# Graph network, first layer: the merge of node parts in one piece or in seven

### What does this kernel compute?

```python
# x: 6250 nodes x 64; src, dst: 206250 edges, sorted by dst
scores = jnp.einsum('ehd,ehd->eh', q[dst], k[src]) / jnp.sqrt(jnp.float32(Dh))
m = jax.ops.segment_max(scores, dst, num_segments=n_nodes)
ex = jnp.exp(scores - m[dst])
denom = jax.ops.segment_sum(ex, dst, num_segments=n_nodes)
alpha = ex / (denom[dst] + 1e-09)
agg = jax.ops.segment_sum(alpha[:, :, None] * v[src], dst, num_segments=N)
return agg.reshape(N, D) @ Wo
x = _layernorm(x + that, axis=-1)          # then three more layers
```

### Which lines change?

The backward scan, the subtraction, the exponential, the spreading matmul, the scaling, the sum and the transposes work in seven pieces of the line: six of 512 parts and, at its end, one of 160. The forward scan stays in one piece. The pieces go from the last to the first. The summing scan now runs backwards, so that the first part of a node holds its sum; the comparison that marks the parts with an index in bounds looks the other way accordingly. A piece's scans begin at the first element of the piece after it, which carries the running value over. The rows that are scattered lie in the buffer `onehot` in place of `big`, and the scatters go in the order of the pieces. VectorE's order is: the backward scan of a piece, the subtraction of the piece after it, the scaling and sum of the piece two after it.

```diff
--- before.py
+++ after.py
@@ -204,6 +204,7 @@
         parts_in = sem("parts_in")
         parts_ps = sem("parts_ps")
         parts_act = sem("parts_act")
+        parts_rows = sem("parts_rows")
         parts_out = sem("parts_out")
         parts_back = sem("parts_back")
         code_ps = sem("code_ps")
@@ -285,7 +286,7 @@
         line_c = part_line_in[0:H, 0:PARTS + 1]
         line_m = work[0:H, 0:PARTS]
         assert PARTS <= 8 * GROUP * D
-        part_rows = big[:, 0:PART_TILES * A].rearrange("p (c f) -> p c f", f=A)
+        part_rows = onehot[:].rearrange("p u k e -> p (u k e)")[:, 0:PART_TILES * A].rearrange("p (c f) -> p c f", f=A)
         node_parts = big[:, PART_TILES * A:PART_TILES * A + NODE_TILES * A].rearrange("p (t f) -> p t f", f=A)
 
         W = NODE_TILES * D
@@ -406,6 +407,26 @@
         norms += [(name, i) for name in ("attend", "gin") for i in range(CHUNKS)]
         nth = {key: n + 1 for n, key in enumerate(norms)}
 
+        pieces = list(range(LINE_BANKS))[::-1]
+        assert LINE_BANKS == PART_BANKS
+        chain = ["forward", ("backward", pieces[0])]
+        exps_and_rows = ["line"]
+        for b in pieces:
+            chain += [("backward", b - 1), ("less", b)] if b else [("less", b)]
+            exps_and_rows.append(("exp", b))
+            if b < pieces[0]:
+                chain += [("scaled", b + 1), ("summed", b + 1)]
+            if b + 2 <= pieces[0]:
+                exps_and_rows.append(("rows", b + 2))
+        chain += [("scaled", 0), ("summed", 0)]
+        exps_and_rows += [("rows", 1), ("rows", 0)]
+        nth_chain = {key: n + 1 for n, key in enumerate(chain)}
+        nth_act = {key: n + 1 for n, key in enumerate(exps_and_rows)}
+
+        def piece(b, more=0):
+
+            return slice(512 * b, min(512 * (b + 1) + more, PARTS))
+
         def last_of(name):
 
             return nth[name, CHUNKS - 1]
@@ -823,13 +844,24 @@
                 last = nc.scalar.copy(line_a.rearrange("h (g k w) -> h g k w", k=GROUP, w=2)[:, :, k, :],
                                       banks(k)[0:H, 0:2 * GROUPS].rearrange("h (g w) -> h g w", w=2))
             last.then_inc(parts_act, 1)
-            act.wait_ge(parts, 4)
-            nc.scalar.activation(line_m, line_m, ACT.Exp, scale=-1.0).then_inc(parts_act, 1)
-            for b in range(PART_BANKS):
+
+            def weight(b):
+
+                act.wait_ge(parts_chain, nth_chain["less", b])
+                nc.scalar.activation(line_m[:, piece(b)], line_m[:, piece(b)], ACT.Exp, scale=-1.0).then_inc(parts_act, 1)
+
+            def put_rows(b):
+
                 n = min(PART_TILES - 4 * b, 4)
-                act.wait_ge(parts_ps, GROUP + LINE_BANKS + b + 1)
+                act.wait_ge(parts_rows, pieces.index(b) + 1)
                 nc.scalar.copy(part_rows[:, 4 * b:4 * b + n, :], banks(b).rearrange("p (c f) -> p c f", f=P)[:, 0:n, 0:A]
                                ).then_inc(parts_act, 1)
+            for b in pieces:
+                weight(b)
+                if b + 2 <= pieces[0]:
+                    put_rows(b + 2)
+            put_rows(1)
+            put_rows(0)
 
         def mix_out_act(act):
 
@@ -1128,17 +1160,26 @@
             for k in range(GROUP):
                 nc.tensor.matmul(banks(k)[0:H, 0:2 * GROUPS], ident[0:H * GROUP, k:H * GROUP:GROUP],
                                  part_max.rearrange("p g w -> p (g w)"), start=True, stop=True).then_inc(parts_ps, 1)
-            pe.wait_ge(parts_act, 2)
             pe.wait_ge(A0["score_ps"], GROUPS)
-            for b in range(LINE_BANKS):
-                n = min(PARTS - 512 * b, 512)
-                nc.tensor.matmul(banks(b)[0:A, 0:n], head_rows[:], line_m[:, 512 * b:512 * b + n], start=True, stop=True
-                                 ).then_inc(parts_ps, 1)
-            pe.wait_ge(parts, 6)
-            for c in range(PART_TILES):
-                last = nc.tensor.transpose(banks(c // 4)[:, c % 4 * P:(c % 4 + 1) * P], part_t[:, c * P:(c + 1) * P], ident[:])
-                if c % 4 == 3 or c == PART_TILES - 1:
-                    last.then_inc(parts_ps, 1)
+
+            def spread(b):
+
+                pe.wait_ge(parts_act, nth_act["exp", b])
+                n = piece(b).stop - piece(b).start
+                nc.tensor.matmul(banks(b)[0:A, 0:n], head_rows[:], line_m[:, piece(b)], start=True, stop=True).then_inc(parts_ps, 1)
+
+            def turn_rows(b):
+
+                pe.wait_ge(parts_chain, nth_chain["summed", max(b - 1, 0)])
+                for c in range(4 * b, min(4 * (b + 1), PART_TILES)):
+                    last = nc.tensor.transpose(banks(b)[:, c % 4 * P:(c % 4 + 1) * P], part_t[:, c * P:(c + 1) * P], ident[:])
+                last.then_inc(parts_rows, 1)
+            for b in pieces:
+                spread(b)
+                if b + 2 <= pieces[0]:
+                    turn_rows(b + 2)
+            turn_rows(1)
+            turn_rows(0)
 
         def turn_chunk_sums(pe, i, O, freed):
 
@@ -1183,7 +1224,7 @@
                     last = nc.tensor.matmul(chunk_v[1][:, t, :], chunk_l[:, t * P:(t + 1) * P], w_2n[:], start=True, stop=True)
                 last.then_inc(K1["proj_ps"], 1)
 
-            pe.wait_ge(parts_act, 2 + PART_BANKS)
+            pe.wait_ge(parts_act, len(exps_and_rows))
             turn_chunk_sums(pe, 0, O0, O0["whole"])
             turn_chunk_sums(pe, 1, O0, O0["whole"])
             pe.wait_ge(parts_out, 16 * PART_TILES)
@@ -1579,20 +1620,39 @@
             dve.wait_ge(parts, 2)
             dve.wait_ge(parts_act, 1)
             nc.vector.tensor_tensor_scan(line_m, line_c[:, 0:PARTS], line_a, -BIG, ALU.add, ALU.max).then_inc(parts_chain, 1)
-            dve.wait_ge(parts_chain, 1)
-            nc.vector.tensor_tensor_scan(line_m[:, ::-1], line_c[:, 1:PARTS + 1][:, ::-1], line_m[:, ::-1], -BIG,
-                                         ALU.add, ALU.max).then_inc(parts, 1)
-            dve.wait_ge(parts, 3)
-            nc.vector.tensor_tensor(line_m, line_m, line_a, ALU.subtract).then_inc(parts, 1)
-            for b in range(LINE_BANKS):
-                dve.wait_ge(parts_ps, GROUP + b + 1)
-                n = min(PARTS - 512 * b, 512)
-                to = part_t[0:A, 512 * b:512 * b + n]
-                last = nc.vector.tensor_tensor(to, to, banks(b)[0:A, 0:n], ALU.mult)
-            last.then_inc(parts, 1)
-            dve.wait_ge(parts, 5)
-            nc.vector.tensor_tensor_scan(part_t[0:A, 0:PARTS], same[0:A, 0:PARTS], part_t[0:A, 0:PARTS], 0.0,
-                                         ALU.mult, ALU.add).then_inc(parts, 1)
+
+            def backward(b):
+
+                at = piece(b, 1)
+                after = "forward" if b == pieces[0] else ("backward", b + 1)
+                dve.wait_ge(parts_chain, nth_chain[after])
+                nc.vector.tensor_tensor_scan(line_m[:, at][:, ::-1], line_c[:, at.start + 1:at.stop + 1][:, ::-1], line_m[:, at][:, ::-1],
+                                             -BIG, ALU.add, ALU.max).then_inc(parts_chain, 1)
+
+            def less(b):
+
+                dve.wait_ge(parts_chain, nth_chain["backward", max(b - 1, 0)])
+                nc.vector.tensor_tensor(line_m[:, piece(b)], line_m[:, piece(b)], line_a[:, piece(b)], ALU.subtract).then_inc(parts_chain, 1)
+
+            def sum_up(b):
+
+                dve.wait_ge(parts_ps, GROUP + pieces.index(b) + 1)
+                at = piece(b)
+                to = part_t[0:A, at]
+                nc.vector.tensor_tensor(to, to, banks(b)[0:A, 0:at.stop - at.start], ALU.mult).then_inc(parts_chain, 1)
+                dve.wait_ge(parts_chain, nth_chain["scaled", b])
+                at = piece(b, 1)
+                to = part_t[0:A, at]
+                nc.vector.tensor_tensor_scan(to[:, ::-1], same[0:A, at.start + 1:at.stop + 1][:, ::-1], to[:, ::-1], 0.0,
+                                             ALU.mult, ALU.add).then_inc(parts_chain, 1)
+            backward(pieces[0])
+            for b in pieces:
+                if b:
+                    backward(b - 1)
+                less(b)
+                if b < pieces[0]:
+                    sum_up(b + 1)
+            sum_up(0)
 
         def gated_dve(dve, regs):
             dve.wait_ge(zeroed, 2)
@@ -1792,7 +1852,7 @@
             sp.wait_ge(lines_out, LINES_OUT)
             sp.dma_start(starts[:], start_line.rearrange("c p -> (c p)").rearrange("(a n) -> a n", a=1)).then_inc(starts_in, 16)
             for n in range(2):
-                sp.dma_start(nat_parts[:, n, :], part_line[0, P + n:P + n + PART_TILES * P].rearrange("(c e) -> c e", e=P)
+                sp.dma_start(nat_parts[:, n, :], part_line[0, P - n:P - n + PART_TILES * P].rearrange("(c e) -> c e", e=P)
                              ).then_inc(starts_in, 16)
             sp.wait_ge(graph_cast, 5)
             sp.dma_start(cut_tiles.rearrange("(c p) e -> p c e", p=P), nat_cuts).then_inc(cuts_out, 16)
@@ -1849,8 +1909,8 @@
             pool.wait_ge(graph_out, 2)
```

(6 more changed lines are left out.)

### Where does the old version spend its time?

The page is one execution under the profiler, slowest core; times in us unless marked ns, Lnnn a source line. Parts: engine busy times, 40 slices in busy tenths (PEclk is TensorE's granted clock), DMA queues, the critical chain, the costliest instruction groups (busy, mean ns, idle before and its releaser), DMA issues.

```text
span 10028.3 us, 208528 instructions
## 1 busy us (share of the span) xinstructions
PE 7740.5 (77%) x62918; PEld 6951.9 (69%) x62918; DVE 6910.1 (69%) x17234; ACT 3073.6 (31%) x3970; POOL 7185.3 (72%) x7644
## 2 busy tenths in 40 slices
PE   6777777757888888767777777688888878888887
PEld 5676676645666666666666666577777767777776
DVE  5777777756777777766666666777777767767767
ACT  2222222212111111131111111355555545555554
POOL 5777777754777777657777777577777767777775
PEclk7777777768999999978888888899999989999998
DMA  5333333312222222234444444211111111111111
GB/s 117 80 80 79 80 80 80 79 46 40 47 47 46 48 46 46 40 93 104 104 103 104 104 104 103 65 37 37 35 37 37 35 36 37 35 38 38 35 38 31
DMA packets 1227576, 619.22 MB, mean 62 GB/s; under 512 B 1067729, under 2 KB 1096355, under 8 KB 1226676
## 3 DMA queue, kind: packets, MB, share of 16 engines
q0 software_dynamic: 241248, 352.27, 16.2%
q1 hardware_dynamic: 985556, 257.15, 11.6%
HBM read 587.74 MB, written 24.85 MB: 61 GB/s over the span
## 4 chain that ended last, share of the span: by engine, by line
POOL 63%; issue 24%; PE 5%; DVE 4%; DMA 3%; ACT 1%; DVEq 0%; SPq 0%; ACTq 0%; POOLq 0%
POOL work L728 26%; POOL work L703 23%; POOL work L680 14%; PE psum L1068 1%; DMA work<-kv_table,src_idx 1%; PE psum L1388 1%; DVE big L1433 0%; ACT big L806 0%; PE psum L1089 0%; PE psum L1019 0%; PE psum L996 0%; DMA work<-x_table,src_idx 0%; DVE big L1487 0%; PE psum L1042 0%; DVE psum L1513 0%
## 5 line engine op out<-in xcount | busy, mean ns | idle before, releaser
L728 POOL DMA_INDIRECT work<-kv_table,src_idx x3224 | 3042.1, 944 | 1120.1 <-issue 1019.2
L1487 DVE TENSOR_TENSOR acc<-acc,psum 64x128 f32 (+1 forms) x4040 | 1135.7, 281 | 1065.1 <-PE psum L1068 833.5
L680 POOL DMA_INDIRECT work<-xt_table,src_idx x1487 | 1408.5, 947 | 491.2 <-issue 452.3
L1388 PE MATMUL psum<-big 128*128 128x192 bf16 x18918 | 1680.1, 251 | 1.1 <-issue 0.9
L1388 PEld LDWEIGHTS psum<-big 128*128 128x128 bf16 x18918 | 1594.0, 100 | 86.9 <-issue 80.0
L703 POOL DMA_INDIRECT work<-y_table,src_idx x1387 | 1319.9, 952 | 429.4 <-issue 420.3
L703 POOL DMA_INDIRECT work<-x_table,src_idx x1387 | 1314.1, 947 | 432.9 <-issue 419.0
L1068 PE MATMUL psum<-onehot,work 128*64 128x128 f32 x6464 | 924.2, 304 | 544.1 <-DMA work<-x_table,src_idx 191.4
L1469 DVE TENSOR_TENSOR onehot<-psum,dst_rel 128x1024 f32<-128x1024 f32 x1010 | 1224.2, 1212 | 116.9 <-issue 66.2
L1068 PEld LDWEIGHTS psum<-onehot,work 128*64 128x64 f32 x6464 | 815.7, 154 | 626.3 <-issue 419.5
L1487 DVE TENSOR_TENSOR big<-big,psum 64x128 f32 (+1 forms) x4040 | 1136.5, 281 | 28.4 <-DVE acc L1487 25.1
(11 more groups left out here) (254 smaller groups left out, 9699.7 us busy)
## 6 DMA issues: line engine op xcount, KB each, us to landing
work<-q_table SPq DMA_DIRECT2D x3232, 32.0 KB
work<-kv_table,src_idx POOLq DMA_INDIRECT x3224
edge_in<-in_edge_attr_dram SPq DMA_DIRECT2D x201, 256.0 KB
onehot_t<-code_line SPq DMA_DIRECT2D x50, 576.0 KB
edge_in<-in_edge_attr_dram SPq DMA_DIRECT2D x201, 128.0 KB
work<-xt_table,src_idx POOLq DMA_INDIRECT x1487
work<-x_table,src_idx POOLq DMA_INDIRECT x1387
work<-y_table,src_idx POOLq DMA_INDIRECT x1387
```

Source lines behind the costliest of these rows:

```text
L680: pool.indirect_dma_start(gin_rows[:, g % 4, k, :], None, xt_table, bass.IndirectOffsetOnAxis(src_idx[:, t:t + 1], 0)).then_inc(row_gather ...
L728: pool.indirect_dma_start(gathered_rows(u, width)[:, k, :], None, table, bass.IndirectOffsetOnAxis(src_idx[:, t:t + 1], 0)).then_inc(C["ga ...
L1388: mm = nc.tensor.matmul(dense_ps[:, q // 2, q % 2, :], slot(t, s)[:, q * P:(q + 1) * P], parts_of[:, t, :], start=False, stop=t == BLOCKS ...
L1487: nc.vector.tensor_tensor(to, to, of(k)[0:width, 0:P], ALU.add).then_inc(C["added"], 1)
```

### What were the times without the change?

| what | value |
|---|---|
| median of three runs (lowest, highest) | 10043.68 us (10041.58, 10048.95) |
| profiled execution: its time, its span | 10030.15 us, 10028.3 us |
| busy: PE, VectorE, ScalarE, GpSimd | 77%, 69%, 31%, 72% |
| merge: first scan starts, last scatter starts | 2183.18, 2256.57 us |
| forward scan L1581, backward scan L1583, summing scan L1594 | 6.88, 6.88, 6.89 us |
| ScalarE copy of four turned tiles, L831 | 0.39 us |
| last scatter lands, after its start | 2.1 us |
| read back of `node_parts`, from issue to landing | 10.65 us |

### What was expected?

The prediction took a serial chain through all engines, then GpSimd's 26 scatters, as the bound. Starting the scatters early, less one pause, was to save 21.7 us, giving 10022 us, range 10011 to 10030.

### Faster or slower?

New time over old: 0.9981, so close to no change.

| | before | after |
|---|---|---|
| median of the timed runs (lowest, highest; runs) | 10041.81 us (10032.18, 10051.63; 22) | 10021.30 us (10011.86, 10029.53; 22) |
| ratio, 95% interval | | 0.9981 (0.9975 to 0.9987) |
| profiled execution: its time, its span (us) | 10030.15, 10028.3 | 10021.99, 10020.1 |
| busy: PE, VectorE, ScalarE, GpSimd | 77%, 69%, 31%, 72% | 77%, 69%, 31%, 72% |
| first scan starts (us into the span) | 2183.18 | 2184.19 |

The kernel became 20.5 us faster by the medians, 0.19% by the ratio; the interval of the ratio, 13 to 25 us, has 0.2% inside it. The stretch of the change shows the difference sharply: from the first scan to the first use of the parts it went from 86.22 to 65.97 us, 20.25 us less.

A forecast was written before the change was run, and what follows sets the result against it.

The forecast's parts named there:

- The saving: Over the merge: last scatter starts at 2234.9 against 2256.57, 21.7 us less, with landing and read back unchanged.
- What bounds the stretch: In the merge: one serial chain through all engines while GpSimd idles; once begun, its 26 scatters of 1.28 us are the bound.
- the next bound: VectorE's chain in the merge, 3.9 us a 512-part piece, against 5.1 us for GpSimd's four scatters.
- When the scatters begin: After the forward scan: four backward scans, three subtractions, two sums, about 8.7 us; first scatter starts near 2201.3.
- When the scatters resume behind the first, two-tile piece: At GpSimd: the next piece's rows come at about 2204.7, and scatters resume near 2205.5.
- the length of the pause: At GpSimd after the first piece's two tiles: a pause of some 1.7 us.
- The scatters keep their pace of 1.28 us: At GpSimd after resuming: 23 more intervals of 1.28 us put the last scatter's start at 2234.9.
- strongest way to the other side: Scatters slow beside busy VectorE, or handovers cost over 1.3 us more; 2 us for each of seven pieces gives 10035 us.
- The costs of a piece on the other engines: Per 512-part piece: VectorE 1.2, 0.7, 0.7 and 1.2 us, 3.9 in all; TensorE 1.7 spreading, 0.7 for four transposes.
- No later stage gains or loses: In the program after the merge: no change in time; the landing and read back also stay as they are.

### Why was the prediction right, and where its sum was off?

The prediction was 10022 us with a range of 10011 to 10030; 10021.3 us were measured. It gave 0.58 to faster by over 0.2%, 0.40 to within 0.2%; the measured 0.19% lies just inside the second, with an interval (13 to 25 us) that reaches over the line, 0.2% or 20.1 us, to both sides. That the time is met within 1 us is in part luck. The saving was put at 21.7 us and came to 20.5 by the medians; the sum started from 10043.68 us, the median of three runs of the kernel before, which with 22 runs is 10041.81, and the two differences nearly cancel.

**What bounds the stretch: right.** The prediction said that the merge was one serial chain through the engines, with GpSimd idle until its end, and that after the change GpSimd's 26 scatters are the bound as soon as they begin. The main cause of the gain is this overlap. With the pieces kept and only the first scatter held back until all rows were there, the last scatter started 69.57 us after the first scan, against 53.17 in the changed kernel and 73.39 before: 16.4 of the 20.2 us are the scatters' overlap and 3.8 us the overlap of the other engines. With 7 scatters in place of 26 (ratio to the kernel before 0.9969, 0.9959 to 0.9979) the last one started at 37.64 us, so the other engines have 15.5 us to spare. The prediction named VectorE as the next bound, at 3.9 us a piece. The pace of the other engines is indeed 4.0 us a piece, but from the third piece on (ScalarE's copies start at 2205.28, 2209.30, 2213.31 and 2217.32) ScalarE and TensorE take turns at it, and VectorE waits for TensorE's spread values, 0.93 us before 2212.26 and 2.07 us before 2216.28.

**When the scatters begin: right.** It counted four backward scans, three subtractions and two sums of pieces behind the forward scan, and put the first scatter 18.1 us after the first scan's start. It was 18.15 us, in place of 41.41. The stretch of VectorE's operations within it was put at 8.7 us and took 8.62, from 2191.07 to 2199.69.

**When the scatters resume behind the first, two-tile piece: right; the length of the pause: not.** Predicted was a resumption 22.3 us after the first scan; it was 22.25, as the second piece's rows set it. GpSimd was expected to pause for some 1.7 us beyond its usual 0.30 and paused for 0.64 (0.94 in all), because the first scatter lasted 1.87 us in place of 1.03.

**The scatters keep their pace of 1.28 us: off.** This is the term that was mis-sized. The 23 intervals from the resumption to the last scatter should have taken 29.4 us and took 2237.36 - 2206.44 = 30.9. The 1.5 us make the last scatter 20.2 us earlier in place of 21.7, hardly more than the 20.1 us that make 0.2%. They come from VectorE operations that read two inputs from SBUF. A scatter that begins while one runs lasts longer than 0.97 us, as the timeline of the changed kernel shows (VectorE's scans L1646, subtraction L1635, product L1642 and the sums of `acc` L1494, GpSimd's scatters L1914):

```profile
2202.14 1.22 DVE L1646 TENSOR_TENSOR_SCAN big<-big 68x513 f32<-68x513 f32 x1
...
2202.34 1.87 POOL L1914 DMA_INDIRECT part_sums<-onehot,part_index  x1 [55.32 <-ACT work L851]
...
2205.86 1.22 DVE L1646 TENSOR_TENSOR_SCAN big<-big 68x513 f32<-68x513 f32 x1
...
2206.44 1.42 POOL L1914 DMA_INDIRECT part_sums<-onehot,part_index  x1 [0.94 <-ACT work L851]
...
2208.22 0.68 DVE L1635 TENSOR_TENSOR work<-work,big 4x512 f32<-4x512 f32 x1
...
2209.44 0.97 POOL L1914 DMA_INDIRECT part_sums<-onehot,part_index  x1 [0.30 <-issue]
2209.54 1.22 DVE L1646 TENSOR_TENSOR_SCAN big<-big 68x513 f32<-68x513 f32 x1
...
2210.68 0.65 DVE L1635 TENSOR_TENSOR work<-work,big 4x512 f32<-4x512 f32 x1
2210.72 1.47 POOL L1914 DMA_INDIRECT part_sums<-onehot,part_index  x1 [0.30 <-issue]
...
2212.26 0.68 DVE L1642 TENSOR_TENSOR big<-big,psum 68x512 f32<-68x512 f32 x1 [0.93 <-PE psum L1169]
2212.49 0.97 POOL L1914 DMA_INDIRECT part_sums<-onehot,part_index  x1 [0.30 <-issue]
2212.98 1.22 DVE L1646 TENSOR_TENSOR_SCAN big<-big 68x513 f32<-68x513 f32 x1
...
2213.77 1.21 POOL L1914 DMA_INDIRECT part_sums<-onehot,part_index  x1 [0.31 <-ACT onehot L857]
...
2216.28 0.68 DVE L1642 TENSOR_TENSOR big<-big,psum 68x512 f32<-68x512 f32 x1 [2.07 <-PE psum L1169]
2216.56 0.97 POOL L1914 DMA_INDIRECT part_sums<-onehot,part_index  x1 [0.30 <-issue]
2216.99 1.22 DVE L1646 TENSOR_TENSOR_SCAN big<-big 68x513 f32<-68x513 f32 x1
...
2217.84 1.16 POOL L1914 DMA_INDIRECT part_sums<-onehot,part_index  x1 [0.30 <-ACT onehot L857]
...
2218.32 1.29 DVE L1494 TENSOR_TENSOR big<-acc,big 128x512 f32<-128x512 f32 x2
2219.30 1.16 POOL L1914 DMA_INDIRECT part_sums<-onehot,part_index  x1 [0.30 <-issue]
```

The scatter at 2202.34 begins with 1.02 us of a scan to go and lasts 1.87, the one at 2206.44 with 0.64 to go and lasts 1.42. The one at 2209.44 begins 0.10 us ahead of a scan and lasts 0.97. The one at 2210.72 begins with 0.61 us of the subtraction to go and lasts 1.47, the one at 2213.77 with 0.43 us of a scan to go and lasts 1.21, the one at 2217.84 with 0.37 to go and lasts 1.16, and the one at 2219.30 with 0.31 of the second sum L1494 to go and lasts 1.16. Those at 2212.49 and 2216.56 begin within the product, whose second input is in PSUM, and last 0.97. So the extra length is what is left of the operation less 0.1 to 0.2 us, and there is none for an operation with one SBUF input. With 28 further additions put beside the last scatters, each of the last thirteen scatters lasted 1.15 us when both inputs were in SBUF and each of the last fourteen 0.97 us when one was in PSUM, with VectorE as busy. When the same scatters were held back until all pieces were done, all lasted 0.97 to 1.03 us, as in the kernel before.

The prediction had named the effect, scatters that slow down beside a busy VectorE, as its strongest way to the other side, and had put 2 us for each of the seven pieces on it or on the handovers. It exists and costs 1.5 us, because from the resumption on only five of 24 scatters begin with more than 0.1 us of such an operation to go (1.42, 1.47, 1.21, 1.16 and 1.16 us, 1.6 us above five times 0.97). The first scatter of all lasted 1.87 us, but the time until the second piece's rows came hid that. What the handovers of the pieces cost the other engines does not reach GpSimd: they have 15.5 us to spare.

**The costs of a piece on the other engines: low for TensorE, and hidden.** The spreading was put at 1.7 us, the pace of seven in a row, and took 1.97 by itself, the four transposes at 0.7 and took 1.12. The 0.7 is the mean of 26 transposes in 4.56 us of the kernel before; the granted clock rose within that stretch, from 0.50 (the lower level, 1.2 GHz) until 2224.50 to a mean of 0.86 over the 2 us behind it. In the changed kernel it was 0.50 beside all transposes of rows. VectorE's terms 1.2, 0.7, 0.7 and 1.2 us were said to follow from the length, but 512 of 3232 parts give 1.09, 0.56, 0.68 and 1.09; the terms as written are what the pieces took (1.19, 0.68, 0.67 and 1.22). They add to 3.8 us and not to 3.9, and 2 us more for each of seven pieces give 10036 us and not 10035. None of this moves the forecast, since GpSimd is the bound.

The Trainium skill, in "SBUF — State Buffer", section "Who interferes with whom", states that a VectorE instruction with two SBUF inputs contends with a GpSimd instruction that reads SBUF, and one with at most one SBUF input, outside certain fast modes, does not. The trace agrees: 1.15 against 0.97 us. The same section reports a probe in which a tensor_tensor did not stall a DMA, and infers that it occupies only the reading side, while the descriptor work needs the writing side. For these indirect DMAs, whose indices lie in SBUF, the tensor_tensor with two SBUF inputs lengthened each by 0.18 us. Whether the reading of the indices or the descriptor work is held up, no run here separates.

**No later stage gains or loses: not contradicted, and not sharp.** From the first use of the merged parts to its end the program took 7758.9 us in the trace of the kernel before, and 7758.2 to 7769.9 us in five traces of kernels with the change, the same code in all six. A systematic effect of a few us there would not be seen. The scatters' overlap (16.4) and the other engines' part (3.8) add to the 20.2 us of the stretch, and the ratio's 19 us (13 to 25) leave room for some 7 us elsewhere, not for more.

### What carries over to other kernels?

When a serial chain feeds an engine that then works at a fixed pace of its own, cut the chain so that this engine starts early: the gain is the time by which its first item comes earlier, less the pauses after it and less what the overlap slows it down. Here that is 23.26 - 0.64 - 2.4 = 20.2 us: the first scatter comes 23.26 us earlier, the pause is 0.64 us above the usual 0.30, and the scatters are together 2.4 us longer than in the kernel before. A smaller first piece brings the start forward but covers less; the 160-part piece fed two scatters and was followed by a pause of 0.9 us. Beside GpSimd's indirect DMAs, VectorE's operand in PSUM instead of a second one in SBUF saves the DMA some tenths of a us each time they meet, which is worth having only where GpSimd is the bound.

### What did the runs show of the hardware?

A VectorE operation with two SBUF inputs holds up an indirect DMA that GpSimd begins while it runs: up to 1.87 us in place of 0.97, by what is left of the operation less 0.1 to 0.2 us. One that begins after the scatter does not (0.97 us with a scan 0.10 us behind the scatter's start), and that scan lasted 1.22 us as the others did. The addition with one input from PSUM does not hold it up either (0.97 us). In a steady stream of such additions, one every 0.725 us, the scatters fell into step with them at exactly two additions each (1.45 us).

GpSimd needed 1.1 us from the end of ScalarE's copy to the start of its first scatter, in the kernel before (2223.08 + 0.39 to 2224.59) as in the changed one (2200.94 + 0.27 to 2202.34), both after more than 50 us of idleness. For a scatter that waited for rows later it was less: 0.77 us in the changed kernel (2205.28 + 0.39 to 2206.44), after an idle time of 0.94 us, and with one scatter for each piece 0.79 us (2203.30 + 0.39 to 2204.48), after 2.26. Why the first takes longer is open. Before the change, by contrast, ScalarE's exponential began 0.04 us after VectorE's subtraction had ended (2197.00 + 3.51 to 2200.55), and TensorE 0.04 us after the exponential (2200.55 + 2.90 to 2203.49).
